# GpSimd's quotient of a tile put ahead of the next tile's two products, in the first turns and in all others

## The chip, the cores and the metric

The kernel runs on one core of a Trainium2 chip. The metric is the device time in microseconds (us); smaller is better. In the texts PE is TensorE, DVE is VectorE, ACT is ScalarE, POOL is GpSimd and SP is SyncE.

## The reference, cut to what matters

The input is 16 tiles of 128 tokens with 512 channels. Each tile is one batch entry of an attention-like recurrence, and then goes through a feed-forward layer with 8 experts (two per token) and a shared expert.

```
k = layernorm(x); v = ctx
step over time, per channel:  y = (A p + E v) / (A q + E);  p, q = A2 p + E2 v, A2 q + E2
x = x + y
h = layernorm(x)
x = x + sum over the two chosen experts of prob * down(silu(gate(h)) * up(h))
      + sigmoid(h @ wg) * shared_down(silu(shared_gate(h)) * shared_up(h))
```

## The kernel before, in words

The order of every engine's work is written out by hand, one list for each engine, tied together by semaphores. The first phase goes over the 16 tiles in turns; three tiles are begun ahead of the loop of turns (the first turns), and from turn 4 on each turn i works on the recurrence of tile i and on units of the shared expert of earlier tiles. PE is the engine that has most to do from some 100 us on. After the turns comes a phase over 39 slots of 128 gathered rows for the eight experts.

The recurrence of a tile t passes over four engines:

- ACT normalizes x (first_norm, L680), PE transposes the result (keys_t, L971), DVE adds the growth (keys, L1247), ACT takes the exponentials (both_exps, L711 and L712, semaphore exps).
- POOL multiplies by the context: first_product (L462, semaphore v1) and second_product (L466, semaphore v2).
- DVE scans over time twice (scan_e L1252, scan_ev L1255), adds the present step (add_now, L1262, semaphore nd) and takes four reciprocals of 128x128 each (L1269, semaphore rcp).
- POOL multiplies numerator and reciprocal: quotient, L470, and then a small one, L473, whose semaphore y_rdy releases PE.
- PE transposes y back (y_back, L971, tile YT), and DVE adds it to x and takes the statistics of the second norm (residual_and_stats, L1287, L1272, L1277, semaphore agg2).

POOL also works out the factors of both norms in three or four tiny steps (norm: L433, L435, L437; mean and first_norm_steps: L444, L453, L455, L457), the low halves of the weights (shared_d_lo L534 for the shared expert, expert_lo L485 for an expert), the scales of an expert in ten tiny steps (scales, L507 to L517), and sends the lists of tokens by DMA (scatter, L528). ACT's second_norm (L703) waits for norm, and its square_row (L696) for mean.

DVE works out a shared-expert unit in two steps (hidden, L1382 and L1384), ACT copies its high half (unit_hi, L745), DVE forms the low half (hidden_lo, L1389, tile hx), and PE's down product of that unit (L1083, tile DN) waits for it. The low halves of the shared expert's gate and up weights are DVE's (shared_gu_lo, L1364). Near the end of a turn DVE has small_steps, tiny operations for the routing (L1303 to L1348), and behind them the turn's last hidden_lo and hidden.

A turn with an even number begins the scales of one expert: POOL has one expert_lo in it and scales at its end. A turn with an odd number from 7 on has two expert_lo. In both, the order of POOL is what this change touches.

Of the kernel before, what the change touches and what calls it, by code (L numbers as in the profile page):

```python
# [54 lines left out]
SHARED, ROUTER = E, E + 1  # L55
# [60 lines left out]
def build(nc, x, ctx_t, wu, wr, wgu, wd, out):  # L116
    ctx = ExitStack()
    with ctx:
# [138 lines left out]
        def chunks(ap):  # L257
            return ap.rearrange("p (c t) -> p c t", t=P)
# [142 lines left out]
        def _(pool):  # L401
# [27 lines left out]
            def norm(t, k, stats_rdy, steps, used):  # L429

                pool.wait_ge(stats_rdy, t + 1)
                wait_from(pool, used, t)
                nc.gpsimd.tensor_scalar(nrm[:, k, 0:1], mv[:, k, 1:2], EPS, None, ALU.add).then_inc(steps, 1)  # L433
                pool.wait_ge(steps, t * NORM_STEPS + 1)
                nc.gpsimd.tensor_tensor(nrm[:, k, 2:3], nrm[:, k, 0:1], mhalf[:], ALU.pow).then_inc(steps, 1)  # L435
                pool.wait_ge(steps, t * NORM_STEPS + 2)
                nc.gpsimd.tensor_scalar(nrm[:, k, 3:4], nrm[:, k, 2:3], mv[:, k, 0:1], -1.0, ALU.mult,  # L437
                                        ALU.mult).then_inc(steps, 1)
# [7 lines left out]
            def first_norm_steps(t):  # L446

                if t < ACT_STATS:
                    norm(t, 0, agg1, norm1, k_rdy)
                    return  # L450
                pool.wait_ge(agg1, t + 1)
                pool.wait_ge(k_rdy, t)
                nc.gpsimd.tensor_scalar(nrm[:, 0, 0:1], row_sq[:], 1.0 / H, EPS, ALU.mult, ALU.add).then_inc(norm1, 1)  # L453
                pool.wait_ge(norm1, t * NORM_STEPS + 1)
                nc.gpsimd.tensor_tensor(nrm[:, 0, 2:3], nrm[:, 0, 0:1], mhalf[:], ALU.pow).then_inc(norm1, 1)  # L455
                pool.wait_ge(norm1, t * NORM_STEPS + 2)
                nc.gpsimd.tensor_tensor(nrm[:, 0, 3:4], nrm[:, 0, 2:3], neg_mean[:], ALU.mult).then_inc(norm1, 1)  # L457

            def first_product(t):
                pool.wait_ge(c_ld, t * 16 + 16)  # L460
                pool.wait_ge(exps, t + 1)
                nc.gpsimd.tensor_tensor(wkv(t, 1), wkv(t, 0), part(cb, t), ALU.mult).then_inc(v1, 1)  # L462

            def second_product(t):
                wait_from(pool, y_t, t - 1)
                nc.gpsimd.tensor_tensor(wkv(t, 3), wkv(t, 2), part(cb, t), ALU.mult).then_inc(v2, 1)  # L466

            def quotient(t):
                pool.wait_ge(rcp, t * HC + HC)
                nc.gpsimd.tensor_tensor(wkv(t, 3), wkv(t, 3), wkv(t, 2), ALU.mult).then_inc(ymul, 1)  # L470

                pool.wait_ge(ymul, t + 1)
                nc.gpsimd.tensor_scalar(chunks(wkv(t, 3))[:, :, 0:1], chunks(part(cb, t))[:, :, 0:1], 1.0, None,  # L473
                                        ALU.mult).then_inc(y_rdy, 1)
# [68 lines left out]
                                    ALU.mult).then_inc(scale_step, 1)  # L543
            first_product(1)
            second_product(1)
            pool.wait_ge(nd, 2)
            quotient(0)
            first_norm_steps(2)
            quotient(1)
# [3 lines left out]
            first_product(2)  # L553
            first_norm_steps(3)
            second_product(2)
            first_product(3)
            second_product(3)
            shared_d_lo(0)
            quotient(2)
            mean(4)  # L560
            first_norm_steps(4)
            pool.wait_ge(nd, 4)
            shared_d_lo(1)
            norm(2, 1, agg2, norm2, xn_rdy)
            mean(5)
            first_norm_steps(5)
            first_product(4)
            second_product(4)
            quotient(3)

            def turn(i, j, sq_e, hi_e, ws_e, lo_e):
                scatter(i - 4)
                if i + 2 < B:
                    mean(i + 2)

                pool.wait_ge(nd, i + 1)
                pool.wait_ge(masked, (i - 2) * 2)
                if lo_e is not None:
                    expert_lo(lo_e, 1)
                norm(i - 1, 1, agg2, norm2, xn_rdy)  # L580
                if i == LAG + 1:
                    shared_d_lo(2)
                if lo_e is not None:
                    expert_lo(lo_e, 2)
                if ws_e is not None:
                    expert_lo(ws_e, 0)
                if i + 2 < B:
                    first_norm_steps(i + 2)
                if i == LAG + 1:
                    shared_d_lo(3)  # L590
                if i + 1 < B:
                    first_product(i + 1)
                    second_product(i + 1)
                quotient(i)
                if sq_e is not None:
                    scales(sq_e + 2, sq_e)

# [638 lines left out]
        def _(dve):  # L1236
# [202 lines left out]
            first_stats(3)  # L1439
            act_lo(0)  # L1440
            dve.wait_ge(consts, CONSTS)
            shared_gu_lo(0)
            scan_e(2)
            act_lo(1)
            scan_ev(2)
            add_now(2)
# [18 lines left out]
            reciprocals(3, 0, 2)  # L1465
            hidden_lo(2, 0)
            keys(4)
            reciprocals(3, 2, 2)
            act_lo(2)
            small_steps(1, 0)  # L1470
            hidden(3, 1, SHARED)

            def turn(i, j, sq_e, hi_e, ws_e, lo_e):
                n = j * SU
# [244 lines left out]
```

## Time and profile before

| | us |
|---|---|
| median of 3 runs | 552.39 (552.17 to 553.98) |
| the profiled execution | 554.43 |
| its span, first to last instruction | 552.6 |
| PE busy | 476.1 (86% of the span) |
| DVE busy | 419.0 (76%) |
| POOL busy | 338.0 (61%) |
| ACT busy | 289.1 (52%) |

In the profile's picture of 40 slices PE is busy in less than 90% of all slices up to slice 8 (about 110 us), and in 90% or more of nearly every slice after it. A line of the timeline gives the start, the duration, the engine, the line of the kernel, what is written from what, and in brackets how long the engine sat idle before and what ended that.

### The profile page before, as it was taken

Reading aid. Unit: us, or ns where it says so; the run is one execution under the profiler, and the core shown is the slowest. Engines: PE = TensorE matmul, PEld = TensorE weight load, DVE = VectorE, ACT = ScalarE, POOL = GpSimd, SP = SyncE. Lnnn points to the kernel's source line nnn. Section 1 sums busy time; section 2 is a strip of 40 time slices with the busy share of each in tenths; the row PEclk is TensorE's granted clock in tenths of the full one; section 3 lists DMA queues with packets and bytes.
Section 4 is the critical chain, followed back from the end, with each engine's and each line's share of the span. In section 5 each row is a group of like instructions: output and inputs, shape, how many; then the busy total and the mean of one; then the engine's idle time right before and its main releaser. Section 6 shows DMA issues by size and latency. Waiting matters only on the chain.

```text
span 552.6 us, 11301 instructions
## 1 busy us (share of the span) xinstructions
PE 476.1 (86%) x3293; PEld 318.0 (58%) x3293; DVE 419.0 (76%) x932; ACT 289.1 (52%) x579; POOL 338.0 (61%) x431
## 2 busy tenths in 40 slices
PE   0036568999999999899999998999999999999991
PEld 0024345777767677677676776745545555555540
DVE  5879789898989899889899666766655666666661
ACT  4768475478587685785863755423332333333320
POOL 5676647875858858858586563505465655555442
PEclk9999697999999999999999999999999999999997
DMA  7982011131333314313232301414566866766644
GB/s 281 365 317 87 19 38 46 34 98 40 135 98 103 135 41 165 97 40 135 78 134 61 136 3 52 115 60 79 100 114 123 142 121 111 128 113 123 106 59 57
DMA packets 25933, 59.22 MB, mean 107 GB/s; under 512 B 6314, under 2 KB 6314, under 8 KB 24338
## 3 DMA queue, kind: packets, MB, share of 16 engines
q0 software_dynamic: 9824, 20.90, 21.3%
q1 hardware_dynamic: 16050, 37.59, 19.4%
q8 instruction: 29, 0.48, 0.4%
q14 instruction: 30, 0.25, 0.1%
HBM read 37.83 MB, written 20.65 MB: 106 GB/s over the span
## 4 chain that ended last, share of the span: by engine, by line
PE 26%; DMA 7%; DVE 7%; issue 6%; POOL 4%; SPq 3%; ACT 2%; POOLq 0%; ACTq 0%; DVEq 0%
PE GU L1028 11%; PE DN L1043 5%; DMA out<-wall,cb 5%; PE GU L1067 4%; SPq L389 3%; PE DN L1083 2%; PE XT L971 2%; DMA xb<-xn_rows,cb 1%; PE HS L971 1%; DVE wall L1269 1%; POOL wall L485 1%; DMA out<-xb 1%; DVE th L1382 1%; ACT junk L666 1%; DVE hx L1389 1%
## 5 line engine op out<-in xcount | busy, mean ns | idle before, releaser
L1067 PE MATMUL GU<-xt,wall 128*128 128x256 f16 x1536 | 191.4, 276 | 3.7 <-DVE HS L1384 2.3
L1067 PEld LDWEIGHTS GU<-xt,wall 128*128 128x128 f16 x1536 | 150.2, 99 | 35.9 <-DVE HS L1384 2.7
L641 POOL DMA_INDIRECT out<-wall,cb x39 | 62.0, 1590 | 77.6 <-DVE wall L1654 38.3
L1083 PE MATMUL DN<-wall,hx 128*128 128x512 f16 x384 | 95.7, 386 | 2.4 <-DVE hx L1389 2.1
L736 ACT ACTIVATE th<-GU,scl 128x256 f32<-128x256 f32 x103 | 48.6, 472 | 87.0 <-PE GU L1067 46.0
L1389 DVE TENSOR_TENSOR hx<-HS,hx 128x256 f16<-128x256 f32 x103 | 43.0, 418 | 62.9 <-ACT hx L745 62.9
L745 ACT ACTIVATE hx<-HS 128x256 f16<-128x256 f32 x103 | 39.1, 379 | 94.8 <-PE HS L971 61.0
L1028 PE MATMUL GU<-wall,kb 128*128 x240 | 61.4, 379 | 0.2 <-DVE kb L1585 0.2
L1083 PEld LDWEIGHTS DN<-wall,hx 128*128 128x128 f16 x384 | 37.4, 99 | 38.3 <-DVE hx L1389 4.1
L1028 PE MATMUL GU<-wall,xnb 128*128 x228 | 58.5, 379 | 0.4 <-DVE xnb L1585 0.4
L1382 DVE SCALAR_TENSOR_TENSOR th<-th,GU 128x256 f32<-128x256 f32 x103 | 41.7, 405 | 21.2 <-ACT th L736 21.2
L1043 PE MATMUL DN<-wall,hx 128*128 x234 | 56.9, 379 | 1.0 <-DVE hx L1389 1.0
L1269 DVE RECIPROCAL wall<-wall 128x128 f32<-128x128 f32 x64 | 57.3, 926 | 0.1
L631 POOL DMA_INDIRECT xb<-xn_rows,cb x39 | 39.9, 1024 | 19.4 <-issue 12.8
L528 POOL DMA_INDIRECT lists<-toki,posi x32 | 36.0, 1125 | 11.8 <-issue 5.4
L1043 PEld LDWEIGHTS DN<-wall,hx 128*128 128x128 f16 x234 | 22.9, 98 | 28.6 <-issue 1.5
L971 PE MATMUL YT<-ident,wall 128*128 128x128 f32 x64 | 12.0, 318 | 30.8 <-POOL wall L473 29.4
L485 POOL TENSOR_TENSOR wall<-wall 128x1024 f16<-128x1024 f32 x18 | 38.4, 2138 | 0.1
L1028 PEld LDWEIGHTS GU<-wall,kb 128*128 128x128 f16 x240 | 23.5, 98 | 20.0 <-issue 0.5
L1028 PEld LDWEIGHTS GU<-wall,xnb 128*128 128x128 f16 x228 | 22.3, 98 | 19.0 <-issue 0.9
L1384 DVE SCALAR_TENSOR_TENSOR HS<-th,scl,GU 128x256 f32<-128x256 f32 x64 | 31.3, 489 | 2.3
L1654 DVE TENSOR_SCALAR wall<-DN,scl,cb 128x512 f32<-128x512 f32 x39 | 31.3, 802 | 1.9 <-PE DN L1043 1.9
(174 smaller groups left out, 795.2 us busy)
## 6 DMA issues: line engine op xcount, KB each, us to landing
wall<-wgu SPq DMA_DIRECT2D x12, 1024.0 KB, 5.6
wall<-wd SPq DMA_DIRECT2D x12, 512.0 KB, 7.3
out<-xb SPq DMA_DIRECT2D x20, 256.0 KB, 2.3
xb<-x SPq DMA_DIRECT2D x16, 256.0 KB, 2.9
cb<-ctx_t SPq DMA_DIRECT2D x16, 256.0 KB, 2.7
xn_rows<-xnb SPq DMA_DIRECT2D x16, 256.0 KB, 2.1
xb<-xn_rows,cb POOLq DMA_INDIRECT x39, 4.3
out<-wall,cb POOLq DMA_INDIRECT x39, 4.9
```

What stands on the lines that cost most here:

```text
L485: ins = nc.gpsimd.tensor_tensor(lo, span(wall, raw, GUW // 2), hi, ALU.subtract)
L631: pool.indirect_dma_start(xg[r], None, xn_dram, bass.IndirectOffsetOnAxis(ap=idsi[:, j:j + 1], axis=0)).then_inc(gather[r], 16)
L641: pool.indirect_dma_start(out, bass.IndirectOffsetOnAxis(ap=idsa[:, j:j + 1], axis=0), ye[j % RESULTS], None, compute_op=ALU.add).then_inc ...
L736: nc.scalar.activation(th[par][:], GU[par][:, 0:IE], ACT.Tanh, scale=scale(row, TANH)).then_inc(tanh, 1)
L745: nc.scalar.activation(hx[par][:, 0:IE], HS[:, 0:IE] if n < N_EXP else HT[:, 0:IE], ACT.Copy).then_inc(h_hi, 1)
L1028: ins = nc.tensor.matmul(GU[par][:], lhs(xp, c), gate_up(base, wp, c), start=m == 0, stop=m == 3 * HC - 1)
L1043: ins = nc.tensor.matmul(DN[j % 2][:], hx[par][:, hp * IE + c * P:hp * IE + (c + 1) * P], down(base, wp, c), start=m == 0, stop=m == 3 * I ...
L1067: ins = nc.tensor.matmul(GU[n % 2][:, g * 2 * P:(g + 1) * 2 * P], gate_up(sh_base(u // 2), wp, c)[:, f:f + P], xt_pair(n // PU * 2, xp, c) ...
L1083: ins = nc.tensor.matmul(DN[a][:], hx[n % 2][:, hp * IE + a * P:hp * IE + (a + 1) * P], down(sh_base(u // 2), wp, u % 2), start=u == 0 and ...
L1269: nc.vector.reciprocal(a, a).then_inc(rcp, 1)
L1382: STT(th[par][:], th[par][:], 1.0, GU[par][:, 0:IE], ALU.add, ALU.mult).then_inc(a1, 1)
L1389: TT(hx[par][:, IE:2 * IE], HS[:, 0:IE] if n < N_EXP else HT[:, 0:IE], hx[par][:, 0:IE], ALU.subtract).then_inc(h_lo, 1)
```

## The change

Four things are done in one edit; nothing that is computed changes.

1. In the first turns two waits of POOL for nd (additions of DVE) are gone: the one ahead of quotient(0) and the one ahead of shared_d_lo(1). quotient(2) goes from behind product(3) and shared_d_lo(0) to in front of product(3); quotient(3) goes in front of the products of tile 4.
2. In every turn from 4 on, quotient(i) goes in front of first_product(i + 1) and second_product(i + 1).
3. In every turn with two expert_lo, norm(i - 1) goes in front of the first one, not behind it.
4. On DVE, scan_e(2) goes in front of shared_gu_lo(0), and hidden(3) in front of the last two reciprocals of tile 3.

```diff
             first_product(1)
             second_product(1)
-            pool.wait_ge(nd, 2)
             quotient(0)
             first_norm_steps(2)
             quotient(1)
...
             first_norm_steps(3)
             second_product(2)
+            quotient(2)
             first_product(3)
             second_product(3)
             shared_d_lo(0)
-            quotient(2)
             mean(4)
             first_norm_steps(4)
-            pool.wait_ge(nd, 4)
             shared_d_lo(1)
             norm(2, 1, agg2, norm2, xn_rdy)
             mean(5)
             first_norm_steps(5)
+            quotient(3)
             first_product(4)
             second_product(4)
-            quotient(3)
...
                 pool.wait_ge(masked, (i - 2) * 2)
+                norm(i - 1, 1, agg2, norm2, xn_rdy)
                 if lo_e is not None:
                     expert_lo(lo_e, 1)
-                norm(i - 1, 1, agg2, norm2, xn_rdy)
...
+                quotient(i)
                 if i + 1 < B:
                     first_product(i + 1)
                     second_product(i + 1)
-                quotient(i)
                 if sq_e is not None:
                     scales(sq_e + 2, sq_e)
...
+            scan_e(2)
             shared_gu_lo(0)
-            scan_e(2)
...
             keys(4)
+            hidden(3, 1, SHARED)
             reciprocals(3, 2, 2)
             act_lo(2)
             small_steps(1, 0)
-            hidden(3, 1, SHARED)
```

POOL in the first turns, before: the second product of tile 2 (L466), the two products of tile 3, shared_d_lo(0) (L534), quotient(2) (L470, L473) and mean(4) (L444).

```order
L466 TENSOR_TENSOR wall<-wall,cb 128x512
L462 TENSOR_TENSOR wall<-wall,cb 128x512
L466 TENSOR_TENSOR wall<-wall,cb 128x512
L534 TENSOR_TENSOR wall<-wall 128x1024
L470 TENSOR_TENSOR wall<-wall 128x512
L473 TENSOR_SCALAR wall<-cb 128x4
L444 TENSOR_SCALAR neg_mean<-row_sum 128x1
```

The same place after the change:

```order
L466 TENSOR_TENSOR wall<-wall,cb 128x512
L470 TENSOR_TENSOR wall<-wall 128x512
L473 TENSOR_SCALAR wall<-cb 128x4
L462 TENSOR_TENSOR wall<-wall,cb 128x512
L466 TENSOR_TENSOR wall<-wall,cb 128x512
L534 TENSOR_TENSOR wall<-wall 128x1024
L444 TENSOR_SCALAR neg_mean<-row_sum 128x1
```

The quotient has moved up over three large operations; mean(4) has the same work in front of it as before.

POOL at the end of turn 8, an even one, before: the last steps of first_norm_steps, the two products of tile 9, quotient(8), and the first steps of scales.

```order
L455 TENSOR_TENSOR nrm<-nrm,mhalf 128x1
L457 TENSOR_TENSOR nrm<-nrm,neg_mean 128x1
L462 TENSOR_TENSOR wall<-wall,cb 128x512
L466 TENSOR_TENSOR wall<-wall,cb 128x512
L470 TENSOR_TENSOR wall<-wall 128x512
L473 TENSOR_SCALAR wall<-cb 128x4
L507 TENSOR_SCALAR scf<-sci 128x4
L508 TENSOR_SCALAR scf<-scf 128x2
```

The same place after the change:

```order
L455 TENSOR_TENSOR nrm<-nrm,mhalf 128x1
L457 TENSOR_TENSOR nrm<-nrm,neg_mean 128x1
L470 TENSOR_TENSOR wall<-wall 128x512
L473 TENSOR_SCALAR wall<-cb 128x4
L462 TENSOR_TENSOR wall<-wall,cb 128x512
L466 TENSOR_TENSOR wall<-wall,cb 128x512
L507 TENSOR_SCALAR scf<-sci 128x4
L508 TENSOR_SCALAR scf<-scf 128x2
```

The products now stand between the quotient and the scales.

## Rows read from the trace of the kernel before

**Rows 1.** Waits of PE from 0 to 112 us: total, times, longest.

```profile
PE YT L971 <- POOL wall L473: 27.0, 4, 12.6
```

**Rows 2.** Waits of PE from 110 to 310 us.

```profile
PE YT L971 <- POOL wall L473: 2.4, 4, 0.6
PE DN L1083 <- DVE hx L1389: 2.1, 5, 0.5
PE XT L971 <- ACT xnb L703: 1.7, 4, 0.4
```

**Rows 3.** Timeline: scan_e(1), and quotient(0) with its wait.

```profile
24.21 2.21 DVE L1252 TENSOR_TENSOR_SCAN wall<-by_time,wall 128x512 f32<-128x512 f32 x1
...
28.86 1.27 POOL L470 TENSOR_TENSOR wall<-wall 128x512 f32<-128x512 f32 x1 [3.53 <-DVE wall L1262]
```

**Rows 4.** Timeline from 48 to 65 us, DVE and POOL.

```profile
48.92 3.38 DVE L1269 RECIPROCAL wall<-wall 128x128 f32<-128x128 f32 x4
...
50.98 1.27 POOL L462 TENSOR_TENSOR wall<-wall,cb 128x512 f32<-128x512 f32 x1 [4.93 <-ACT wall L712]
...
53.01 2.63 DVE L1364 SCALAR_TENSOR_TENSOR wall<-wall,scl 128x2048 f16<-128x2048 f32 x1
...
56.74 1.96 DVE L1252 TENSOR_TENSOR_SCAN wall<-by_time,wall 128x512 f32<-128x512 f32 x1
57.58 2.17 POOL L470 TENSOR_TENSOR wall<-wall 128x512 f32<-128x512 f32 x1
...
60.84 0.22 POOL L444 TENSOR_SCALAR neg_mean<-row_sum 128x1 f32<-128x1 f32 x1
...
64.09 0.42 DVE L1389 TENSOR_TENSOR hx<-HS,hx 128x256 f16<-128x256 f32 x1 [3.26 <-ACT hx L745]
```

**Rows 5.** Timeline from 69 to 105 us: POOL, DVE and PE.

```profile
69.64 0.27 POOL L437 TENSOR_SCALAR nrm<-nrm,mv 128x1 f32<-128x1 f32 x1
...
70.04 2.35 DVE L1364 SCALAR_TENSOR_TENSOR wall<-wall,scl 128x2048 f16<-128x2048 f32 x1
...
74.85 1.75 DVE L1269 RECIPROCAL wall<-wall 128x128 f32<-128x128 f32 x2
...
81.52 2.18 POOL L470 TENSOR_TENSOR wall<-wall 128x512 f32<-128x512 f32 x1
...
84.86 1.12 PE L971 MATMUL YT<-ident,wall 128*128 128x128 f32 x4 [6.85 <-POOL wall L473]
...
86.13 2.72 PE L1067 MATMUL GU<-xt,wall 128*128 128x256 f16 x12
...
92.83 1.47 PE L1067 MATMUL GU<-xt,wall 128*128 128x256 f16 x12
...
94.52 1.45 PE L1083 MATMUL DN<-wall,hx 128*128 128x512 f16 x6 [0.21 <-POOL wall L534]
...
104.41 1.22 DVE L1252 TENSOR_TENSOR_SCAN wall<-by_time,wall 128x512 f32<-128x512 f32 x1
```

**Rows 6.** One stretch: PE, PEld, DVE, ACT, POOL busy, granted clock, DMA share, GB/s.

```profile
78.00:86.00 8.00, 1.15 (x12) 1.09 (x12) 6.42 (x7) 3.30 (x8) 6.65 (x5) 0.67 0.04 3
```

**Rows 7.** Timeline, end of turn 8, an even one: DVE and PE.

```profile
171.49 0.94 DVE L1269 RECIPROCAL wall<-wall 128x128 f32<-128x128 f32 x1
...
174.10 0.64 DVE L1324 TENSOR_SCALAR sci<-scw 128x2 int32<-128x2 int32 x1
...
175.35 0.42 DVE L1389 TENSOR_TENSOR hx<-HS,hx 128x256 f16<-128x256 f32 x1
...
176.47 1.46 PE L1083 MATMUL DN<-wall,hx 128*128 128x512 f16 x6
```

**Rows 8.** Timeline, turn 7, an odd one: POOL, ACT, DVE.

```profile
146.96 2.16 POOL L485 TENSOR_TENSOR wall<-wall 128x1024 f16<-128x1024 f32 x1
...
150.47 0.81 ACT L703 ACTIVATE xnb<-xb,nrm 128x512 f32<-128x512 f32 x1 [2.59 <-POOL nrm L437]
...
156.28 1.15 DVE L1328 TENSOR_TENSOR pos<-ones,pos 128x16 f32<-128x16 f32 x1
```

## The prediction

> **What bounds the kernel now.** I read the waits by engine first, then the timeline of the stretches where PE waits. The waits of PE split the kernel in two. Up to 112 us PE stands 27.0 us for POOL's L473, the end of a quotient, four times [rows 1]. From 110 to 310 us PE is nearly always busy; what is left are 2.4 us for the same L473, 2.1 us for DVE's hidden_lo and 1.7 us for ACT's second_norm [rows 2]. So the first part is bound by the chain through POOL, DVE and ACT, and from about 94 us on PE sets the pace.
>
> The timeline shows a second thing. Certain operations of DVE and POOL do not run side by side. A scan takes 1.22 us with nothing large on POOL, but 2.21 for tile 1 and 1.96 for tile 3 with POOL operations around it; POOL's L470 takes 1.27 alone and 2.17 among the scans of tile 3 [rows 3 to 5]. They alternate: L470, issued at 57.58, ended at 59.75, one turn after the scan that had stood ready before it [rows 4]. I call this taking turns at the port. Reciprocals take no part (quotient(0) ran in 1.27 beside them [rows 3]), but tiny DVE operations from SBUF do: L1324, with 2 elements a partition, took 0.64, and L1328, with 16, took 1.15 [rows 7, 8]. So what is moved on POOL has two prices: when it ends, and which of DVE's work it now meets.
>
> **The change part by part.** Times are on the profiled execution, 554.43 us with a span of 552.6; it stands 2.0 above the median of 552.39, and differences are carried over.
>
> *The wait ahead of quotient(0).* Today it runs at 28.86, after 3.53 us of waiting, beside reciprocals; so it stands ready at about 25.3, when the scan that began at 24.21 isn't yet over [rows 3]. Without the wait it takes one turn at the port among DVE's two scans of tile 1, and all of DVE behind them ends later by one quotient less its overlap, about +1.1. PE's transpose comes earlier, but DVE takes up its result only after the reciprocals, so that is worth nothing. Range 0 (the quotient slips in where nobody waits) to +1.3. scan_e(2) ahead of shared_gu_lo(0) could give DVE some 2 us sooner a result that POOL's product must first feed; that product now comes 1.1 late, and I count 0 (range -1 to +0.5). The other removed wait stands ahead of work that waits for ACT anyway: 0.
>
> *quotient(2) ahead of product(3).* The last reciprocal of tile 2 ends at 48.92 + 3.38 = 52.3, with the 1.1 at 53.4. Before, the two products (2 x 1.27, from 50.98) fell into the time in which POOL would have stood for that anyway [rows 4]. Now POOL stands until 53.4, and then come quotient, L473, two products and shared_d_lo(0) (as large as the L485 of rows 8), in turns with DVE's L1364 and two scans: 1.27 + 2.35 + 0.1 + 2.5 + 1.2 + 2.1 + 1.2 = 10.7. So mean(4) comes at 64.1 and not at 60.84. PE's y_back(2) comes at about 57.1, nearly 4 earlier. But it isn't PE that is late next: DVE already stands 3.26 us for ACT's unit_hi(1) [rows 4], and ACT's order puts that behind square_row(4), which waits for mean(4). So ACT, and then DVE, are about 3.2 late from 64 us on. Bounds: +0.5 (POOL wins each turn at the port) to +4.
>
> *quotient(3) ahead of product(4), hidden(3) up.* The last two reciprocals of tile 3 end at 74.85 + 1.75 = 76.6 [rows 5]; with the 3.2, and hidden(3)'s two steps ahead of them (0.9, as twice the 0.42 of hidden_lo), at 80.6. The quotient runs at once, and y_back(3) comes at some 82.3 and not at 84.86. It is also gone from among the scans of tile 4, where it was stretched to 2.18 [rows 5]: 1.2 given back to DVE. DVE's lateness falls from 3.2 to 2.0. PE, early, then waits for DVE (hidden_lo(3), shared_gu_lo(3)) and for POOL's shared_d_lo(2), which stands behind a norm that waits for DVE. The down product at 94.52 waits for exactly that [rows 5]; it comes at 96.6: +2.1. The next wait for L473, which I take at the 2.4 / 4 of rows 2 and less, 0.4, is gone: **head +1.7**, range -3.5 to +4.5.
>
> *Even turns, 6 to 14.* Before, both products were over before the last reciprocal was. Now POOL waits for it, 171.49 + 0.94 = 172.43 [rows 7], and the products end at 172.5 + 1.27 + 0.3 + 2.5 = 176.6. DVE's small_steps lie there. L1324 and L1328 each meet a product, and the second one frees them at 176.6; before, L1324 was through at 174.74. hidden_lo at 175.35 becomes 177.2, its end 177.65; PE's down product at 176.47 needs it [rows 7], so PE waits 1.2. DVE is then 1.9 behind, and at a later hidden_lo of the next turn PE waits another 0.25. Five turns x 1.45 = **+7.2**. Bounds: 0 (the tiny operations slip in between) to +9. In turn 5 the meeting is a tie: +0.5, from 0 to 1.1. In turn 4 PE is late by more than this already.
>
> *Odd turns 7, 9, 11, 13.* norm(i - 1) goes ahead of one L485 of 2.16; for that norm ACT waited 2.59 [rows 8]. The chain ends in PE's waits for xnb and hx, and the quotient's move ends the one for L473: 1.7 / 4 + 2.1 / 5 + 2.4 / 4 = 1.44 a turn [rows 2]. Scales and lists start up to 1.3 later, and so do the two L485 behind norm, but that leaves PE's 1.44. Against it stands 0.15 of a tiny operation behind a product. 4 x (-1.44 + 0.15) = **-5.2**, range -6 to 0. Turn 15 has no products; norm first shortens one wait there: -0.4. Behind the turns nothing is changed, and PE, which is the bound, carries the sum to the end.
>
> The sum: 1.7 + 7.2 + 0.5 - 5.2 - 0.4 = +3.8. That is 558.2 for the profiled execution and **556.2 for the median**.
>
> **The rivals.**
>
> *The early transposes pay (chance 0.13).* Where PE stood 6.85 us for y_back(3), its granted clock over 78 to 86 us was 0.67 [rows 5, 6]; after it 12 matmuls took 2.72 at the lower level, 1.2 GHz, and the same 12 took 1.47 at 2.4 GHz [rows 5]. With the two waits of 7 us shorter PE would keep the upper level. A restart costs about 2.4 (1.25 for the 12, as much for the down products behind them), two of them 4.8. If PE and not DVE were late there, the head would be worth 1.7 - 4.8 = -3.1, and with half of the even turns' loss the sum is 3.8 - 4.8 - 3.6 = -4.6: 547.8. Against it: DVE's 3.26 of waiting for ACT, which nothing shortens. The Trainium skill, "TensorE: Matmul & The Clock Gate", Part 1, calls the throttled level the default, which activity releases; by that rule this rival's gain comes wherever PE's gaps shrink, whoever else is late, and the rows agree that the clock is low behind the gap.
>
> *The even turns cost nothing (0.14).* DVE's tiny operations get ahead of the products, or PE's margin (176.47 against 175.77) is enough. Then the 7.2 falls away: 1.7 + 0.5 - 5.2 - 0.4 = -3.4, 549.0. For it: L1324's start at 174.10 and that of the first product, about 174.0, nearly coincide. Against it: more than one tiny operation contends, and all must be lucky.
>
> *The parts cancel (0.20).* The even turns cost 0.7 each, one meeting and not two: 3.8 - 3.7 = +0.1, 552.5, no change.
>
> *A slot is missed (0.09, on the slow side).* norm(2)'s last step ends at 69.91, 0.13 ahead of DVE's L1364 of 2.35 [rows 5]. From one tenth of lateness more on POOL than on DVE it falls behind it, and ACT's second_norm(2) with it: 3.8 + 2.3 = +6.1, 558.5.
>
> **How the numbers follow.** The forecast has 0.44, with 554.0 to 558.5 as its own range. No change means within 0.3%, 1.7 us, about what can be told apart here. Faster: the first two rivals, 0.27. Slower: 0.42 of the forecast and the slot's 0.09, 0.51. Same: 0.20 and 0.02. The whole range reaches to the second rival and past the slot: 548.5 to 559.2.
>
> **What would show it.** Right: mean(4) at 63 to 65 us, and DVE's wait for unit_hi(1) ending near 67; y_back(2) and y_back(3) earlier, but the down product of 94.52 later by about 2; a wait of PE of about 1.2 for hx in each even turn, with L1324 and L1328 stretched to 1 us or more; no wait for xnb and L473 in the odd turns; the scans of tile 1 stretched by a quotient. Wrong: mean(4) at 61 or earlier, an even and an odd turn together shorter than before, or PE ahead at 94 us. A pair of turns longer by over 0.6 would make the forecast too low.

## The result, and the profile after

The changed kernel took 560.76 us (median of 4 runs, 560.31 to 562.60), the kernel before 552.97 beside it (4 runs, 552.17 to 553.98). The ratio is 1.0147, with a 95% interval of 1.0121 to 1.0173: slower by 7.8 us. The forecast was 556.2 with a range to 559.2. The direction was right, the size was half of what came, and the time lies outside the range.

The profiled execution took 561.15 us with a span of 559.4 (before 552.6). DVE is busy for 430.2 us (before 419.0), POOL 343.4 (338.0), PE 479.1 (476.1).

PE's waits from 0 to 112 us, after the change (total, times, longest), answer to [rows 1]:

```profile
PE YT L969 <- POOL wall L473: 12.4, 3, 9.8
PE YT L969 <- ACT kb L678: 10.3, 2, 7.6
...
PE DN L1081 <- POOL wall L534: 5.1, 2, 3.3
PE DN L1081 <- DVE hx L1387: 3.3, 1, 3.3
```

The wait for the quotient has more than halved, from 27.0, and nothing was won: PE now waits for ACT (7.7 before), for shared_d_lo (0.2 before) and for hidden_lo (not at all before) instead. (Behind line 546 the lines of the changed kernel are 2 lower, so L1387 is the L1389 of before.)

PE's waits from 110 to 310 us answer to [rows 2]:

```profile
PE DN L1081 <- DVE hx L1387: 7.8, 13, 1.1
PE GU L1065 <- DVE HS L1382: 0.6, 1, 0.6
```

The waits for L473 and for xnb are gone as forecast, and hx has taken their place: 7.8 and not 2.1.

The end of turn 8 in the timeline, after the change, answers to [rows 7]:

```profile
173.68 0.94 DVE L1267 RECIPROCAL wall<-wall 128x128 f32<-128x128 f32 x1
...
176.26 1.31 POOL L462 TENSOR_TENSOR wall<-wall,cb 128x512 f32<-128x512 f32 x1
176.42 1.18 DVE L1326 TENSOR_TENSOR pos<-ones,pos 128x16 f32<-128x16 f32 x1
177.65 1.18 DVE L1333 TENSOR_SCALAR sci<-sci 128x2 int32<-128x2 int32 x1
179.09 0.42 DVE L1387 TENSOR_TENSOR hx<-HS,hx 128x256 f16<-128x256 f32 x1
179.56 1.47 PE L1081 MATMUL DN<-wall,hx 128*128 128x512 f16 x6 [0.88 <-DVE hx L1387]
```

Two tiny DVE operations of 16 and 2 elements a partition stand behind one product each, 1.18 us apiece, and PE waits for the hidden_lo behind them. The first is the L1328 of the forecast; the second is not its L1324 but the L1335 of before, which took 0.15 there.

The surprise lies behind the turns. POOL's first add of an expert's result, in the timeline after the change, with the DVE operation that releases it:

```profile
375.81 0.80 DVE L1652 TENSOR_SCALAR wall<-DN,scl,cb 128x512 f32<-128x512 f32 x1
...
378.15 2.17 POOL L639 DMA_INDIRECT out<-wall,cb  x1 [11.00 <-issue]
```

and in the trace of before:

```profile
371.94 0.80 DVE L1654 TENSOR_SCALAR wall<-DN,scl,cb 128x512 f32<-128x512 f32 x1
...
373.01 1.66 POOL L641 DMA_INDIRECT out<-wall,cb  x1 [9.66 <-DVE wall L1654]
```

Before, the add starts 1.07 us after DVE's operation has started, and its issue takes 1.66; after, 2.34 and 2.17. Some 40 us later PE waits for a gathered tile (slot 12):

```profile
415.97 1.11 PE L969 MATMUL XT<-ident,xb 128*128 128x128 f32 x4 [2.91 <-DMA xb<-xn_rows,cb]
```

Before, the waits at slots 12 and 13 were 0.51 and 0.74. So three questions were put to the chip: what each edit costs at the end of the turns, why the edits don't add up, and whether the late add is part of the change or of something else.

### The profile page after: what moved, and what is told of

Its sections match the earlier page's. It is cut to its first block, busy times and chain, and to the rows that moved or that the text cites. A ratio compares the mean times of both kernels' runs of the same rounds, so it can differ in the third digit from the quotient of the medians.

```text
span 559.4 us, 11298 instructions
## 1 busy us (share of the span) xinstructions
PE 479.1 (86%) x3293; PEld 317.6 (57%) x3293; DVE 430.2 (77%) x932; ACT 288.9 (52%) x579; POOL 343.4 (61%) x431
## 4 chain that ended last, share of the span: by engine, by line
PE 30%; DVE 8%; DMA 8%; issue 5%; SPq 2%; ACT 2%; POOLq 0%; DVEq 0%; ACTq 0%
PE GU L1026 12%; DMA out<-wall,cb 6%; PE GU L1065 6%; PE DN L1041 6%; PE DN L1081 4%; PE XT L969 2%; SPq L389 2%; PE HS L969 1%; DVE wall L1267 1%; DMA xb<-xn_rows,cb 1%; DVE hx L1387 1%; DMA out<-xb 1%; DVE th L1380 1%; DVE pos L1326 1%; DVE xb L1394 1%
## 5 line engine op out<-in xcount | busy, mean ns | idle before, releaser
L1387 DVE TENSOR_TENSOR hx<-HS,hx 128x256 f16<-128x256 f32 x103 | 43.0, 417 | 56.5 <-ACT hx L743 47.6
L1081 PEld LDWEIGHTS DN<-wall,hx 128*128 128x128 f16 x384 | 35.9, 99 | 56.4 <-DVE hx L1387 17.5
L528 POOL DMA_INDIRECT lists<-toki,posi x32 | 38.5, 1204 | 10.9 <-issue 6.1
L1041 PEld LDWEIGHTS DN<-wall,hx 128*128 128x128 f16 x234 | 23.0, 98 | 29.2 <-issue 2.6
L470 POOL TENSOR_TENSOR wall<-wall 128x512 f32<-128x512 f32 x16 | 21.3, 1328 | 27.4 <-DVE wall L1267 27.4
```

The lines of the kernel that those rows point to most:

```text
L528: pool.indirect_dma_start(ids_dram, bass.IndirectOffsetOnAxis(ap=posi[:, k:k + 1], axis=0), toki[:, t * LW:(t + 1) * LW], None).then_inc(s ...
L1041: ins = nc.tensor.matmul(DN[j % 2][:], hx[par][:, hp * IE + c * P:hp * IE + (c + 1) * P], down(base, wp, c), start=m == 0, stop=m == 3 * I ...
L1081: ins = nc.tensor.matmul(DN[a][:], hx[n % 2][:, hp * IE + a * P:hp * IE + (a + 1) * P], down(sh_base(u // 2), wp, u % 2), start=u == 0 and ...
L1387: TT(hx[par][:, IE:2 * IE], HS[:, 0:IE] if n < N_EXP else HT[:, 0:IE], hx[par][:, 0:IE], ALU.subtract).then_inc(h_lo, 1)
```

## The experiments

The table has, from each kernel's trace, the start of PE's transpose of y (tile YT, from wall) for four tiles, the span less the last of these, how long ACT stood idle ahead of its first copy of a gathered tile, and how long after DVE's start the first add began. Kernel w is the one with one idle wait less (below); its order of work is that of before.

| kernel | tile 0 | 3 | 4 | 15 | span less 15 | ACT idle | add behind DVE |
|---|---|---|---|---|---|---|---|
| before | 30.51 | 84.86 | 102.97 | 305.20 | 247.4 | 0 | 1.07 |
| w, one idle wait less | 29.59 | 83.82 | 101.81 | 303.95 | 248.2 | 0.99 | 1.09 |
| changed | 27.80 | 81.10 | 103.91 | 308.21 | 251.2 | 1.04 | 2.34 |
| first turns only | 27.57 | 81.28 | 104.10 | 306.13 | 253.5 | 2.40 | 2.32 |
| quotient in turns only | 29.41 | 82.99 | 100.53 | 313.20 | 247.5 | 0.99 | 1.09 |
| norm only | 29.46 | 83.55 | 101.35 | 303.58 | 247.5 | 1.01 | 1.09 |
| first turns and norm | 27.68 | 81.51 | 105.62 | 309.75 | 256.4 | 2.41 | 2.31 |
| first turns, padded | 27.82 | 80.78 | 103.59 | 305.37 | 247.9 | 1.04 | 1.08 |
| changed, padded | 27.60 | 81.79 | 104.61 | 309.16 | 247.7 | 1.01 | 1.08 |
| DVE's moves only | 29.58 | 82.87 | 100.41 | 302.13 | 248.1 | 1.70 | 1.08 |
| changed, padded late | 27.57 | 80.98 | 103.79 | 308.08 | 250.6 | 2.54 | 1.08 |
| both waits gone | 28.31 | 84.72 | 102.46 | 305.16 | 252.6 | 2.54 | 2.46 |
| quotient(2) only | 30.37 | 88.53 | 106.06 | 308.06 | 250.6 | 2.53 | 1.08 |
| DVE and norm | 29.58 | 82.89 | 100.44 | 302.11 | 247.6 | 1.08 | 1.08 |
| changed, again | 27.74 | 81.80 | 104.61 | 308.88 | 254.3 | 2.54 | 2.31 |
| padded late, again | 27.63 | 81.06 | 103.87 | 308.25 | 247.9 | 1.08 | 1.08 |
| both edits of the turns | 29.44 | 83.15 | 100.69 | 305.39 | 250.3 | 2.56 | 1.08 |
| DVE, norm, quotient(3) | 29.55 | 77.30 | 99.52 | 301.03 | 249.1 | 1.80 | 1.08 |

"Padded" means that idle waits, for values long reached, were put into POOL's program.

One thing has to be seen first. The trace of before has tile 0 at 30.51, seven other traces with the same work up to there have it at 29.41 to 29.59 (and one, quotient(2) only, at 30.37). An execution can begin up to 1 us late, before any moved instruction. So shifts below are against kernel w, and where tile 0 itself began late it is said.

**First turns only.** All edits of the first turns and DVE's two moves; the turns as before.

> The kernel before with the edits of the first turns alone (both waits gone, quotient(2) and quotient(3) early, scan_e(2) and hidden(3) early on DVE); the turns from 4 on are as before. The changed kernel had tile 7's transpose 2.1 us later than before and the last tile's 3.0 later, but its end 6.8 later. Theory A (the forecast's: the first turns cost 1.7, and PE carries a lateness unchanged to the end): transposes of tiles 4 to 15 later by 1 to 2, the median by the same. Theory B (a lateness at the end of the turns grows behind them by some 4 us, whatever made it): transposes later by 1 to 2, the median by 4 to 6. Theory C (the 4 us behind the turns come from the turns' own new order, in turns 14 and 15, where GpSimd's later work is placed): median later by at most 2 here.

Measured: 561.20, ratio 1.0121 (1.0080 to 1.0162). Tile 15 is 2.2 later than in kernel w, the time 7.9 above before. It looked like theory B (a lateness at the end of the turns grows behind them); what follows refutes B and leads elsewhere.

**The quotient in the turns only.**

```
+                quotient(i)
                 if i + 1 < B:
                     first_product(i + 1)
                     second_product(i + 1)
-                quotient(i)
```

> The kernel before with quotient(i) ahead of the next tile's products in the turns from 4 on, and nothing else. The forecast's steps: +1.45 for each of 5 even turns, +0.5 in turn 5, and a gain of 0.6 in each odd turn for the wait for L473: +5.4, the median at 558. Rival (an even turn costs nothing, since DVE's tiny operations get in between): -2. Theory B (lateness grows behind the turns): the shift of the end exceeds that of the last tile's transpose by 3 to 4; theory C (the order in turns 14 and 15 does it): the same excess, but none in a kernel without this edit.

Measured: 563.79, ratio 1.0183 (1.0145 to 1.0220). Tile 15 is 9.3 later than in kernel w, and the end by as much less 0.7: lateness doesn't grow behind the turns, theory B falls. The step itself was mis-sized: 5.4 forecast, 9.3 measured, 1.0 to 1.2 in every turn from tile 5 to tile 14, odd or even.

**Norm only.**

```
+                norm(i - 1, 1, agg2, norm2, xn_rdy)
                 if lo_e is not None:
                     expert_lo(lo_e, 1)
-                norm(i - 1, 1, agg2, norm2, xn_rdy)
```

> The kernel before with norm(i - 1) ahead of the first expert_lo in the odd turns, and nothing else. The forecast's step: up to 0.84 a turn (the waits for xnb and hx) in turns 7, 9, 11, 13, and 0.4 in turn 15: -3.8, the median at 549. Rival (ACT's second_norm isn't what PE waits for, or scales and lists that start later cost as much): within 1 of no change.

Measured: 553.52, ratio 1.0010 (0.9986 to 1.0034). Tile 15 is 0.4 earlier than in kernel w. The forecast's -3.8 isn't there: the rival.

**First turns and norm**, that is the changed kernel without the quotient's move in the turns.

> The changed kernel with the order of quotient(i) and the products in the turns from 4 on put back (first turns' edits and norm kept). The forecast's steps: 1.7 - 3.8 = -2.1 against before, 551. Theory B: like the first kernel here, lateness in the turns and 3 to 4 more behind them, unless norm has won it back by then. Theory C: no excess behind the turns; the shift of the end equals that of the last tile's transpose.

Measured: 562.02, ratio 1.0144 (1.0107 to 1.0182), 11 above the forecast's sum, and the excess behind the turns is there without the quotient's move: theory C falls too. What the three kernels with the excess have in common is a POOL program with two instructions fewer, since each removed wait was one: the traces hold 598 GpSimd instructions before and 596 in these three. (Their pages count 11298 in all and before 11301; the third is one of DVE's, 1342 and not 1343, and is gone with DVE's moves alone too.) The execution in this trace is the slowest of the six, 567.83, so its rows can't be put beside the median. Tile 4 and the tiles to 8 are later in it than with the first turns alone, in part by the clock: 12 matmuls at 93.11 took 2.74, and 1.48 in the other trace, behind the same wait of 2.46. Why the clock fell in one of the two stays open.

**First turns, padded.** The two waits are back as waits for a value long reached.

```
             second_product(1)
+            pool.wait_ge(nd, 1)
             quotient(0)
...
             first_norm_steps(4)
+            pool.wait_ge(nd, 3)
             shared_d_lo(1)
```

> The kernel with the first turns' edits alone, but the two waits are kept as waits for a value that has long been reached (nd 1 ahead of quotient(0), nd 3 ahead of shared_d_lo(1)), so that GpSimd's program has as many instructions as before (the one without them has 3 fewer in all). In that one tile 15's transpose was 0.93 us late and the end 7.0 late; ACT stood 2.40 for nothing that the trace names at its first copy behind the turns, and GpSimd's first add took 2.19 and not 1.66. Theory D (the 6 us are instruction loading: with 3 instructions fewer a boundary of the loaded blocks falls where engines stand at the start of the slots): the excess goes away, the end is as late as tile 15's transpose, about +0.9, the median at 554. Theory E (the excess comes from the new order itself, by way of when the gathers and adds run): the median stays at 560 to 561 and the rows behind 356 us stay the same.

Measured: 555.39, ratio 1.0051 (1.0030 to 1.0071), against 1.0121 without the padding. The order of all work is the same. That is theory D (the place of an instruction in POOL's program) and not E (the new order itself).

**The changed kernel, padded** in the same way.

> The changed kernel with the same two idle waits put back, all else as in the change. Theory D: the 3.8 us that arose behind 308 us go away, the median is 3.0 above before, 556.3. Theory E: as the changed kernel, 560 to 561.

Measured: 558.72, ratio 1.0108 (1.0078 to 1.0139). The add is on time and the stretch behind tile 15 is 247.7, 3.5 shorter than in the changed kernel. The time fell by 2 only, to the middle between theory D's 556.3 and theory E's 560; it was taken on another chip, and in this trace tile 15 is 0.95 later than in the changed kernel's. So the price had to be measured on one chip (below).

**One wait less (kernel w).**

```
-            pool.wait_ge(nd, 4)
             shared_d_lo(1)
```

> The kernel before without the wait for nd ahead of shared_d_lo(1), nothing moved. The order of all work is that of before, and the wait costs nothing there; only the instructions behind it stand one or two places earlier in GpSimd's program. Theory D: a change of some us behind the turns is possible from that alone, with rows up to 355 us unchanged. Theory E: no change, 553.

Measured: 553.46, ratio 1.0007 (0.9984 to 1.0030). Here GpSimd has 597 instructions. One fewer does nothing, two do.

**DVE's moves only.**

```
+            scan_e(2)
             shared_gu_lo(0)
-            scan_e(2)
...
             keys(4)
+            hidden(3, 1, SHARED)
             reciprocals(3, 2, 2)
...
-            hidden(3, 1, SHARED)
```

> The kernel before with only DVE's two moves (scan_e(2) ahead of shared_gu_lo(0), hidden(3) ahead of the last two reciprocals of tile 3). The forecast counted 0 for the first and about +0.9 on the reciprocals of tile 3 for the second, most of it hidden behind PE's wait: 553 to 554. Rival: scan_e(2) early lets scan_ev(2), the reciprocals of tile 2 and all behind them run some 1 to 2 us earlier: transposes of tiles 2 and 3 earlier by that, the end by up to 1.

Measured: 552.59, ratio 1.0007 (0.9982 to 1.0031). The rival is right in the trace: tile 3 is 0.95 earlier, tiles 5 to 15 are 1.8 to 1.9 earlier than in kernel w, as scan_e(2) ahead of L1364 lets DVE go on. The time shows no gain.

**The changed kernel, padded late.**

```
             turns(turn, LAG + 1)
+            pool.wait_ge(nd, B - 1)
+            pool.wait_ge(rcp, HC)
+            pool.wait_ge(nd, B)
+            pool.wait_ge(rcp, 2 * HC)
```

Of the four, two become instructions.

> The changed kernel, with two instructions of GpSimd that only wait for values long reached put behind the last turn, so that its program is again as long as before from there on, while all turns and first turns are those of the changed kernel. So far, in all six kernels with the long program GpSimd's first add began 1.07 to 1.09 us after the DVE operation that releases it had begun and took 1.66; in the three with two instructions fewer it began 2.3 after it and took 2.2. Theory D (the place of the first add in GpSimd's program decides): first add back to 1.08 and 1.66, tile 15's transpose as in the changed kernel (3 to 4 later than before), the median 558 to 559. Theory F (the two waits at their old place change something in the first turns that is carried on): first add late as in the changed kernel, 561.

Measured: 558.53, ratio 1.0041 (1.0018 to 1.0064), with the kernel before at 556.33 on this chip. The add is back at 1.08 and 1.66: theory F falls. PE's wait for the gathered tile is 2.4 here all the same.

**Both waits gone**, nothing moved.

```
-            pool.wait_ge(nd, 2)
             quotient(0)
...
-            pool.wait_ge(nd, 4)
             shared_d_lo(1)
```

> The kernel before without both waits for nd, nothing moved; GpSimd's program is two instructions shorter. The forecast's step for quotient(0): DVE up to 1.1 later from tile 1 on, 0 to 1.1 at the end of the turns. Theory D: besides that the first add is late by 1.8 as in the changed kernel and the gathered tiles of slots 12 and 13 come about 2 later: median 555.5 to 557. Theory F: 553 to 554.

Measured: 559.51 beside 556.33, ratio 1.0062 (1.0038 to 1.0086). The add is late in a kernel with the order of before. Tile 15 is 1.2 later than in kernel w, some 0.6 of it from a late start (tile 0 at 28.31, and at 27.57 to 27.82 in the other kernels with an early quotient(0)).

**quotient(2) only.**

```
+            quotient(2)
             first_product(3)
             second_product(3)
             shared_d_lo(0)
-            quotient(2)
```

> The kernel before with quotient(2) ahead of product(3), and nothing else; both waits stay, so the first add should be on time. The forecast's step: mean(4) 2 to 3 later, ACT and DVE about that late from 64 us on, PE's down product of 94.52 late by 2 to 3, the median 555 to 556. Rival (POOL wins its turns at the port, mean(4) later by 0.5 to 1): tile 4's transpose later by 1 at most, 554.

Measured: 558.00 beside 556.33, ratio 1.0033 (1.0005 to 1.0061). Tile 15 is 4.1 later than in kernel w, 3.3 when the late start is taken off. The forecast had 3.2, but not by this way. The timeline of this kernel, PE and ACT:

```profile
68.51 0.66 PE L971 MATMUL YT<-ident,kb 128*128 128x128 f32 x4 [2.12 <-ACT kb L680]
70.51 0.19 PE L1021 MATMUL LG<-mask,tri 128*128 128x8 f16 x1 [1.34 <-DVE mask L1357]
...
70.61 2.72 PE L1067 MATMUL GU<-xt,wall 128*128 128x256 f16 x12
73.13 2.76 PE L1083 MATMUL DN<-wall,hx 128*128 128x512 f16 x6
...
77.37 0.47 ACT L736 ACTIVATE th<-GU,scl 128x256 f32<-128x256 f32 x1 [4.28 <-PE GU L1067]
```

The same place in the trace of before:

```profile
69.58 1.47 PE L1067 MATMUL GU<-xt,wall 128*128 128x256 f16 x12
70.89 1.46 PE L1083 MATMUL DN<-wall,hx 128*128 128x512 f16 x6
...
73.69 0.47 ACT L736 ACTIVATE th<-GU,scl 128x256 f32<-128x256 f32 x1 [2.06 <-PE GU L1067]
```

mean(4) is at 61.40, only 0.56 later than before, and ACT's square_row(4) 1.5 later. PE, which has its early transpose behind it, runs dry at 66 and again at 69; its clock falls to the lower level (0.50 granted from 70 to 76 us, 1.00 in before), 12 matmuls take 2.72 and not 1.47, the down product 2.76 and not 1.46, and ACT waits 4.28 for them. That is the other 2.2. The changed kernel has nearly the same, from 70.04 on: 12 matmuls in 2.72 and the down product in 2.35.

**DVE's moves and norm**, the diffs of these two together.

> The kernel before with DVE's two moves (alone: tile 15's transpose 3.1 earlier than in the trace of before, 1.8 earlier than in the kernel without the one idle wait, and no measurable gain in the median) and with norm first in the odd turns (alone: 0.3 earlier than that kernel, no gain). If the turns' gain is carried to the end: 551 to 552, faster than both kernels by up to 2. Rival (what is won ahead of 355 us is lost at the start of the slots, where ACT's first copy stood still 0 to 2.4 us in the traces so far): 553.

Measured: 553.88 beside 556.33 for before, ratio 0.9959 (0.9932 to 0.9985): faster than both kernels, by 0.4%. Tile 15 is where DVE's moves alone have it (302.11 and 302.13), and those alone gave no gain in the time on their chip. So norm adds nothing that the trace shows.

**The changed kernel again, and padded late again, on one chip.**

> The changed kernel itself, beside the next one on the same chip. Theory D (GpSimd's first add is late by 1.3, and takes 0.5 longer, since its instruction block is loaded only then): the add again 2.3 us behind DVE's release with 2.2 of duration, the time 2 to 3.5 above the next kernel's. Theory F (the first add's lateness is absorbed by waits that come anyway): both times equal within 1.

> The changed kernel with two idle instructions of GpSimd behind the last turn, beside the one before it on the same chip. Theory D: first add at 1.08 behind DVE with 1.66, ratio to before 1.008 to 1.010 where the changed kernel has 1.014. Theory F: the same ratio for both.

Measured: 564.85, ratio 1.0173 (1.0123 to 1.0223), and 559.73, ratio 1.0096 (1.0054 to 1.0137). Two instructions that only stand there make the kernel 5.1 faster by the medians, 4.3 by the ratios; forecast was 2 to 3.5. How sure that is can be seen from the padded kernel itself, which had 1.0041 above and has 1.0096 here. The trace shows what stands between DVE's release and the add. In the stretch from 378.0 to 380.4 us the DMA queues of the first kernel moved one thing (packets, MB, share):

```profile
q14 instruction: 1, 0.01, 0.8%
```

It starts at 378.44, 0.39 behind the start of DVE's releasing operation. In the padded kernel the packet that answers to it starts at 366.65, with POOL's seventh gather. From 366 to 367 us, a row of the timeline and one of the queues:

```profile
366.63 0.95 POOL L633 DMA_INDIRECT xb<-xn_rows,cb  x1 [6.37 <-issue]
q14 instruction: 1, 0.01, 2.1%
```

So there it was loaded long before the add, and in the shorter program only when POOL had been released for the add. (One more packet of q14 comes before either, at 365.79 and 364.51; whose it is no trace says.) All eighteen traces divide in this way. In the five with 596 GpSimd instructions the packet starts 0.38 to 0.42 behind the start of DVE's releasing operation; in the other thirteen it starts within 0.3 of the start of the seventh gather, in kernel w 0.8 behind it. The waiting tile follows. Without padding, PE:

```profile
419.59 0.65 PE L969 MATMUL XT<-ident,xb 128*128 128x128 f32 x4 [4.25 <-DMA xb<-xn_rows,cb]
```

and padded:

```profile
414.15 0.66 PE L973 MATMUL XT<-ident,xb 128*128 128x128 f32 x4 [0.90 <-DMA xb<-xn_rows,cb]
```

Busy time from 412 to 436 us (PE, PEld, DVE, ACT, POOL, granted clock, DMA share, GB/s), without padding:

```profile
412.00:436.00 24.00, 19.75 (x96) 10.25 (x95) 11.00 (x24) 5.63 (x12) 14.88 (x12) 0.93 0.68 116
```

and padded:

```profile
412.00:436.00 24.00, 23.10 (x122) 12.44 (x121) 14.17 (x33) 7.28 (x15) 16.09 (x14) 1.00 0.76 141
```

POOL's queue alternates a gather and an add for slot after slot, so an add that is late makes the gathers behind it late: the first one behind it is issued at 382.87 and at 379.01. PE, behind the wait of 4.25, starts below full clock (0.93 in these 24 us). Not all of the difference between these two traces is the add's: ACT's idle time is 2.54 in one and 1.08 in the other. PE's wait for that gathered tile is 1.9 to 4.3 in the five traces with a late add, and 0.5 to 1.5 in twelve of the thirteen others (2.4 in the first trace of the kernel padded late).

**Both edits of the turns**, without those of the first turns.

> The kernel before with quotient(i) ahead of the next products and norm(i - 1) first in the odd turns, first turns and DVE as before. The forecast's steps: +7.2 + 0.5 - 5.2 - 0.4 = +2.1, the median 2 above before, a pair of turns longer by 0.2. If the two edits' single results simply added up (+9.3 and -0.4 at tile 15's transpose): +9.

Measured: 559.19 beside 555.63, ratio 1.0054 (1.0019 to 1.0090). From tile 3 to tile 15 it loses 2.1 against kernel w: the forecast's 2.1, and not the 9. The parts are not quite the forecast's: an even turn cost 1.2 to 1.3 and not 1.45, turn 5 cost 1.0 and not 0.5, the stretch from tile 4 to 5 cost 0.4 and not 0, and turn 15 gave 0.1 and not 0.4. The time is 3.6 above before, in a trace with 2.56 of ACT's idle time.

PE's waits from 160 to 290 us say why the edits don't add up (total, times, longest). Before:

```profile
PE YT L971 <- POOL wall L473: 1.8, 3, 0.6
PE XT L971 <- ACT xnb L703: 1.3, 3, 0.4
PE DN L1083 <- DVE hx L1389: 1.2, 3, 0.4
```

Norm only:

```profile
PE YT L971 <- POOL wall L473: 5.2, 3, 1.7
```

The quotient only:

```profile
PE DN L1083 <- DVE hx L1389: 8.0, 10, 1.1
PE XT L971 <- ACT xnb L703: 2.3, 3, 0.8
```

Both:

```profile
PE DN L1083 <- DVE hx L1389: 4.3, 7, 1.1
```

Norm alone takes away the waits for xnb and hx, and the quotient behind the products takes them all over (1.8 becomes 5.2). The quotient alone takes away the wait for L473, and xnb and hx take it over, in the odd turns too, where a second tiny operation (L1345, 1.10) meets a product. Only both together leave an odd turn with nothing but 0.24.

**DVE's moves, norm and quotient(3).**

```
+            quotient(3)
             first_product(4)
             second_product(4)
-            quotient(3)
```

> The kernel before with DVE's two moves, norm first in the odd turns, and quotient(3) ahead of the products of tile 4; both waits stay. DVE's moves and norm together put tile 15's transpose 1.8 earlier and the time 2.3 lower. From the sums of the single edits, quotient(3) gives about 2 back (all first-turn edits +1.4, of which quotient(0) +1.2, quotient(2) +4.1, DVE -1.85): another 1 to 2 off, the median 2 to 4 below before. Rival (it gave back only what quotient(2) had lost): as without it.

Measured: 553.21 beside 555.63, ratio 0.9961 (0.9935 to 0.9986). Faster than before by 2.4, like the one without quotient(3), which is the rival of the forecast: tile 15 is another 1.1 earlier, but behind it ACT stood 1.80 and the stretch is 1.5 longer.

## Why the prediction was wrong, point by point

**"Behind the turns nothing is changed, and PE ... carries the sum to the end."** This step failed, and it carries the miss. Nothing was moved there, but two instructions were removed ahead of it, and POOL's first add came late by 1.3 and took 0.5 longer. It did so in all five traces of kernels with two POOL instructions fewer, and in none of the other thirteen; two idle waits, at their old place or behind the last turn, undo it. With ACT's idle time near 1 us the stretch behind tile 15 is 247.5 to 248.2 in seven traces with the add on time, and 251.2 in the changed kernel: 3.4 us. Together with the turns' 4.3 (tile 15, 308.21 against 303.95) this makes 7.7, where the times differ by 7.8 and the spans of these two traces, the changed kernel's and kernel w's, by 7.3. The 3.4 rests on one trace with the late add. With ACT's idle time near 2.5 the stretch is 250.3 to 250.6 with the add on time and 252.6, 253.5, 254.3 and 256.4 with a late one, which is 2 to 6 more. The ratios, late add against padded, give 2.2, 3.9 and 5.9 us where the two kernels ran in different sets, and 4.3 in the set that had both on one chip. So the step is shown and its size lies between 2 and 6 us. I had costed a removed wait by what it waits for, and not as an instruction in a program. The Trainium skill, "Runtime: NRT & Kernel Launch", section "Instruction fetch mechanics", says that each engine's instructions are loaded in blocks of 256 (16 KiB) while the current one runs, and that crossing a boundary costs little, mostly hidden. The packets of q14 agree with a loading in blocks, but not with that size: 31 packets and 0.25 MB in the changed kernel's page, 8 KB each. That it is hidden doesn't hold here, where the load falls between a release and the instruction that it releases.

**The head, +1.7.** Right in sum, and that was luck in good part: the kernel with the first turns' edits has tile 15 1.4 later than kernel w when padded, and 2.2 without padding. The parts measured alone give 0.6 to 1.2, 3.3, -1.8 and -1.1, that is 1.0 to 1.6. Not all were as forecast:

- quotient(0) without its wait, +1.1: 0.6 to 1.2 measured. It took 2.19 us among the two scans of tile 1 as forecast, against 1.27 in [rows 3]:

```profile
24.44 2.19 POOL L470 TENSOR_TENSOR wall<-wall 128x512 f32<-128x512 f32 x1
25.49 2.22 DVE L1253 TENSOR_TENSOR_SCAN wall<-by_time,wall 128x512 f32<-128x512 f32 x1
26.72 1.03 POOL L473 TENSOR_SCALAR wall<-cb 128x4 f32<-128x4 f32 x1
```

- scan_e(2) early, counted 0 with a range to -1: with hidden(3) it gives 1.8, outside that range. The stretch from quotient(0) on was thought to be late by 1.1 anyway; the two effects are of the same size.
- quotient(2), mean(4) at 64.1 and +3.2: mean(4) came at 60.90 (61.40 by itself), and 1.5 came through ACT. By itself quotient(2) began at 52.46 (forecast 52.3 without quotient(0)'s 1.1), and POOL came to mean(4) in 8.9 and not 10.7: it won turns that I had given to DVE. In the changed kernel, quotient(2) also began earlier than forecast, at 51.94 and not 53.4:

```profile
51.94 1.28 POOL L470 TENSOR_TENSOR wall<-wall 128x512 f32<-128x512 f32 x1 [6.31 <-DVE wall L1267]
53.31 2.16 POOL L473 TENSOR_SCALAR wall<-cb 128x4 f32<-128x4 f32 x1
55.52 0.66 PE L969 MATMUL YT<-ident,wall 128*128 128x128 f32 x4 [2.06 <-POOL wall L473]
...
57.90 3.03 POOL L534 TENSOR_TENSOR wall<-wall 128x1024 f16<-128x1024 f32 x1
60.90 1.13 POOL L444 TENSOR_SCALAR neg_mean<-row_sum 128x1 f32<-128x1 f32 x1
...
65.06 0.43 DVE L1387 TENSOR_TENSOR hx<-HS,hx 128x256 f16<-128x256 f32 x1 [3.06 <-ACT hx L743]
```

  Another 2.2 came from PE's clock. I had put the clock among what could be won, as my first rival; a transpose that comes early leaves a gap behind it as well as closing one ahead.
- quotient(3), 1.2 given back and 0.4 of a wait: 1.1 measured (tile 15, 302.11 to 301.03). y_back(3) came at 81.10, forecast 82.3; the clock from 78 to 86 us is at its upper level, where [rows 6] has 0.67:

```profile
78.00:86.00 8.00, 4.83 (x46) 3.42 (x44) 6.16 (x15) 7.94 (x16) 6.22 (x7) 1.00 0.11 35
```

- The down product of 94.52 was to come 2.1 late; it came at 96.03, 1.5 late, and waits for the same L534. PE is behind another wait by then, 3.33 for hidden_lo at 86.69, and its clock has fallen again: the 12 matmuls at 88.00 take 2.72, as those at 86.13 did before [rows 5]. So the gain of the first rival came to nothing.

**Even turns, +1.45 each.** Right in kind, a little less in size. The waits for hx in the changed kernel are 0.88 to 1.09 at the end of turns 6 to 12 and 0.23 to 0.24 in the next turn; forecast 1.2 and 0.25. Turn 14 has 0.35 and 0.85. That falls between the transposes of tiles 14 and 15, and tile 15 is 1.26 further behind than tile 14, since turn 15 has other waits to lose than those for L473 and xnb.

**Odd turns, -1.29 each.** Right for both edits together, and wrong as a sum of single ones: I had booked 0.84 on norm and 0.6 on the quotient, and alone they give 0 and a loss. A pair of turns is 0.1 shorter than before, forecast 0.2 longer. The prediction had named a shorter pair, and a mean(4) at 61 or earlier, as signs that it was wrong; both came.

**Turn 5, +0.5:** tile 5 to 6 is 1.0 longer. **The rivals:** the even turns do cost, norm(2)'s last step began at 70.53, 0.12 ahead of L1362, and missed no slot, and the parts cancel only in the pairs of turns. (The first rival's own 547.8 lay below the stated range, which ended at 548.5.)

What stays open is ACT's idle time at its first copy of a gathered tile, 0 to 2.56 us, in 17 of 18 traces over 0.9. It comes with the order of before as well. In the two sets of runs where before ran at 556.3 and 555.6 it was 2.5 in five of eight traces. In three traces with the add on time and 2.53 to 2.56 the stretch behind tile 15 is 250.3 to 250.6, some 2.7 longer than with 1; with 1.70 and 1.80 it is 248.1 and 249.1. In none of the eighteen traces does an instruction load fall into the idle time. PE's own part shows in the trace of first turns only:

```profile
360.69 0.82 PE L1026 MATMUL GU<-wall,kb 128*128 x3 [2.47 <-DVE kb L1583]
361.60 1.04 PE L969 MATMUL XT<-ident,xb 128*128 128x128 f32 x4
...
363.71 2.14 PE L1081 MATMUL DN<-wall,hx 128*128 128x512 f16 x6
```

After the gap of 2.47 the down product takes 2.14, and 1.46 at the upper clock.

## What to carry to other kernels

Where several engines' chains end nearly together, an edit that shortens one of them is worth nothing alone and can cost what it displaces; work out such edits as a set, and test them as one. An operation that is moved early must be looked at for the gap that it leaves, not only for the one that it fills. And a wait or any other instruction that is added or removed shifts the program of its engine: when a time moves in a part of the kernel that wasn't touched, look whether a stall has come to an instruction that everybody waits for, and put an idle instruction in before a mechanism is sought.

## What was not expected of the hardware

- The instruction load above: an add that starts 1.07 to 1.09 us behind DVE's start in thirteen traces and 2.31 to 2.46 in five, and a price of some 2 to 6 us in the time for 1.8 us on one POOL instruction.
- A tiny POOL operation behind a large one of DVE takes as long as that one's turn: L444, one element a partition, 1.13 us against 0.22 before, ends with the scan that ran from 58.93 to 62.00; L473, four elements, took 2.16 us against 0.24 at 80.81, beside DVE's L1362. An indirect DMA's issue on POOL (L528) took 1.96 and 2.01 us at 84.32 and 86.58, beside DVE's scan and addition, and 1.27 and 0.96 before the change. The Trainium skill, "SBUF — State Buffer", section "Who interferes with whom", says that a DVE instruction with two inputs in SBUF contends with a GpSimd instruction that reads SBUF, and, of DVE's two-port modes, that whoever issues second is blocked for the whole instruction. These rows look like the second also where a scan is the other party; that the two engines then take turns, operation by operation, so that one tiny operation can cost 1.1 to 1.9 us, is what the traces add.
- The same program, with the same work up to there, has its first quotient's transpose at 29.4 to 29.6 or at 30.4 to 30.5, and one chip shows the kernel before 3 us slower than another. Shifts under 1 us can't be read from two traces.
